# A start in another order: cond as one row, row 0's first weights in other pieces, transfers and two engines' work reordered

## The chip, the core and the metric

The kernel runs on one core of a Trainium2 chip. Its time is device microseconds of one execution; lower is better. Everything is in f32, and all weights and inputs come from HBM in each execution.

## The reference

There are B = 8 rows of S = 256 positions and D = 128 channels, and 8 experts. `cond` is an 8 x 8 table: one score for each row and expert.

```
layer 0:  e = argmax(cond[b])
          x1 = x + Wdown[e] (silu(Wup[e] x + bup) * (Wgate[e] x + bgate)) + bdown      (256 hidden)
layer 1:  two best experts k of cond[b], weights w_k from the softmax, normalised
          y  = x1 + shared_mlp(x1) + sum_k w_k expert_k(x1)
          mlp(x) = down (gelu(gate x) * (up x))                                        (512 hidden)
```

Row b thus needs one expert's weights in layer 0 (`w0`, 773 columns x 128 partitions: 5 of biases, 256 up, 256 gate, 256 down) and two in layer 1 (`w1`, 1536 columns each), chosen by `cond`, and the shared ones (1536 columns) once for all rows.

## The kernel before, in words

The five engines run lists of instructions that are written out by hand; semaphores tie them together. x lies with its channels on the partitions, so a weight matrix of 128x128 is the stationary operand and a row's 256 positions stream past it.

**Products.** Layer 0 of rows 0 and 1 multiplies in plain f32, straight from the weights as loaded (`up0_first`, L760; `gate0_first_rows`, L771; `down0_first`, L780). All else is done with operands split in two fp32r parts: `hi` is the value rounded (a cast, mostly on ScalarE), `lo` is the rest (value minus hi, a subtraction, mostly on GpSimd, for hidden values on VectorE). Each product is then three: hi x hi, lo x hi, hi x lo (`product3`, L740). So each weight that arrives passes ScalarE and then GpSimd before TensorE can use it.

**Order.** Layer 1 of a row has six steps of 256 hidden columns: two of the shared MLP (k = 0), two of the first expert (k = 1), two of the second (k = 2). TensorE's gate and up products run two steps ahead of the down products (LAG, L52). Between the steps of row b stand the parts of layer 0 of row b + 2 (AHEAD, L54): its gate and up after step 1 (`up0`), its down after step 5. ScalarE, GpSimd and VectorE have such lists too (each engine's `layer1`): what they do at which step is set by the tables W0_AT and W1_AT (L62, L64) and by the conditions in the code for the first row.

**The start.** SP issues the transfers in one order: `cond` as an 8 x 8 table for routing; `cond` spread to all 128 partitions (for the softmax); shared's first piece; then, once VectorE has found the experts (`routed`), row 0's `w0` in two pieces (`load0_first`, L279: biases, up and gate; then down), row 1's `w0`, shared's second piece, half of the gate and up columns of row 0's first expert (called expert 1 here), shared's third, the rest of expert 1, x, row 2's `w0`, expert 2. x of the first two rows comes on ScalarE's queue. Meanwhile TensorE does 12 bf16 products that nothing reads (`keep_warm`, L882). VectorE does the softmax's small steps, of which ScalarE does the exponential; ScalarE also loads three tables of functions (Exp, Silu, Gelu/Tanh). Expert 2's gate and up columns (1024) are rounded by ScalarE in one instruction and split by GpSimd in one (`rest_w1`, L348).

## Time and profile before

| | us |
|---|---|
| median of 3 runs (127.77 to 129.56) | 127.91 |
| the profiled execution | 128.25 |
| its span | 126.4 |
| TensorE busy | 121.7 (96%) |
| ScalarE busy | 100.5 (80%) |
| VectorE busy | 90.2 (71%) |
| GpSimd busy | 87.1 (69%) |

The granted clock of TensorE was 0.999 on average. PE is TensorE, PEld its weight loads, DVE is VectorE, ACT is ScalarE, POOL is GpSimd, SPq the sequencer of SyncE that issues transfers. In a timeline, the number after the start is how long the record lasts; matmuls overlap, so their pace is read from the distance of their starts. A bracket at the end of a row is the idle time of the engine before it and what ended it. TensorE had no other idle time of its own than at the start of the program.

### The profile page before, as it was taken

The numbers are of one execution on the slowest core, as the hardware profiler recorded it, in microseconds if no ns is written. First come the engines' busy times: TensorE is split into PE (matmuls) and PEld (weight loads), VectorE is DVE, ScalarE is ACT, GpSimd is POOL, SyncE is SP. The second block draws the span as 40 slices with busy tenths as digits, with TensorE's granted clock in tenths as the row PEclk, the third lists the DMA queues.
The fourth block names the chain that finished last, engine by engine and source line by source line (L and its number), as shares of the span: only waits on it lengthen the run. The fifth ranks groups of instructions, "written<-read, shape, count | busy, mean of one in ns | idle before, by whom it ended". The sixth has DMA issues, their size and how long they took to land.

```text
span 126.4 us, 2834 instructions
## 1 busy us (share of the span) xinstructions
PE 121.7 (96%) x1008; PEld 116.7 (92%) x1008; DVE 90.2 (71%) x176; ACT 100.5 (80%) x187; POOL 87.1 (69%) x76
## 2 busy tenths in 40 slices
PE   7969999999999999999999999999999999999991
PEld 2259999999999999999999999999999999999991
DVE  1375895997729974798739974698639975758591
ACT  4388999998679977998779977998769966985660
POOL 0121999999977995699587995699566971597000
PEclk9999999999999999999999999999999999999999
DMA  3789998495495029700783029300780010001001
GB/s 89 209 253 342 424 418 352 134 309 198 132 339 196 0 71 341 258 0 0 265 278 127 0 48 350 150 0 5 243 296 0 5 44 3 0 0 42 5 0 42
DMA packets 5934, 18.85 MB, mean 149 GB/s; under 512 B 800, under 2 KB 1952, under 8 KB 5920
## 3 DMA queue, kind: packets, MB, share of 16 engines
q1 hardware_dynamic: 5776, 18.41, 41.5%
q10 hardware_dynamic: 144, 0.26, 0.8%
q8 instruction: 8, 0.13, 0.5%
q14 instruction: 6, 0.05, 0.1%
HBM read 17.62 MB, written 1.05 MB: 148 GB/s over the span
## 4 chain that ended last, share of the span: by engine, by line
PE 91%; DMA 4%; DVE 1%; ACT 1%; SPq 1%; issue 1%; ACTq 0%
PE up_ps L742 11%; PE up_ps L746 11%; PE up_ps L743 11%; PE gate_ps L746 10%; PE gate_ps L742 10%; PE gate_ps L743 10%; PE out_ps L746 9%; PE out_ps L742 9%; PE out_ps L743 9%; DMA w_raw<-w 3%; PE up_ps L765 1%; DMA route_sb<-cond 1%; PE out_ps L786 1%; PE up_ps L786 1%; PE gate_ps L774 1%; ACT silu L460 1%
## 5 line engine op out<-in xcount | busy, mean ns | idle before, releaser
L351 POOL TENSOR_TENSOR w_lo<-w_raw,w_hi 128x512 fp32r<-128x512 f32 (+1 forms) x31 | 56.5, 1844 | 10.4 <-ACT w_hi L452 10.2
L663 DVE SCALAR_TENSOR_TENSOR up_ps<-gelu_h,mix,up_ps 128x512 f32<-128x512 f32 x31 | 23.4, 754 | 23.4 <-PE up_ps L746 22.4
L481 ACT ACTIVATE gelu_h<-gate_ps 128x512 f32<-128x512 f32 (+1 forms) x49 | 28.9, 592 | 10.3 <-PE gate_ps L746 10.1
L742 PE MATMUL up_ps<-x_hi,w_hi 128*128 128x256 f32 x107 | 29.6, 277 | 0.0
L743 PE MATMUL gate_ps<-x_hi,w_lo 128*128 128x256 f32 x107 | 29.5, 276 | 0.0
L746 PE MATMUL gate_ps<-x_lo,w_hi 128*128 128x256 f32 x107 | 29.5, 276 | 0.0
L742 PE MATMUL gate_ps<-x_hi,w_hi 128*128 128x256 f32 x107 | 29.5, 276 | 0.0
L743 PE MATMUL up_ps<-x_hi,w_lo 128*128 128x256 f32 x107 | 29.5, 276 | 0.0
L746 PE MATMUL up_ps<-x_lo,w_hi 128*128 128x256 f32 x107 | 29.5, 276 | 0.0
L679 DVE TENSOR_TENSOR h_lo<-up_ps,h_hi 128x512 fp32r<-128x512 f32 x42 | 28.7, 684 | 0.1
L452 ACT CAST w_hi<-w_raw 128x512 fp32r<-128x512 f32 (+1 forms) x31 | 26.0, 841 | 2.1 <-PE out_ps L746 2.1
L488 ACT CAST h_hi<-up_ps 128x512 fp32r<-128x512 f32 x42 | 24.5, 583 | 0.5 <-DVE up_ps L663 0.4
L746 PE MATMUL out_ps<-h_lo,w_hi 128*128 128x256 f32 x86 | 23.9, 278 | 0.0
L743 PE MATMUL out_ps<-h_hi,w_lo 128*128 128x256 f32 x86 | 23.7, 276 | 0.0
L742 PE MATMUL out_ps<-h_hi,w_hi 128*128 128x256 f32 x86 | 23.7, 276 | 0.0
L742 PEld LDWEIGHTS up_ps<-x_hi,w_hi 128*128 128x128 f32 x107 | 20.1, 188 | 0.1
L743 PEld LDWEIGHTS up_ps<-x_hi,w_lo 128*128 128x128 f32 x107 | 20.1, 188 | 0.0
L746 PEld LDWEIGHTS up_ps<-x_lo,w_hi 128*128 128x128 f32 x107 | 20.1, 188 | 0.0
L746 PEld LDWEIGHTS gate_ps<-x_lo,w_hi 128*128 128x128 f32 x107 | 20.1, 188 | 0.0
L742 PEld LDWEIGHTS gate_ps<-x_hi,w_hi 128*128 128x128 f32 x107 | 20.1, 188 | 0.0
L743 PEld LDWEIGHTS gate_ps<-x_hi,w_lo 128*128 128x128 f32 x107 | 20.1, 188 | 0.0
L746 PEld LDWEIGHTS out_ps<-h_lo,w_hi 128*128 128x128 f32 x86 | 16.1, 188 | 0.1
(100 smaller groups left out, 196.0 us busy)
## 6 DMA issues: line engine op xcount, KB each, us to landing
w_raw<-w SPq DMA_DIRECT2D x15, 768.0 KB, 4.8
w_raw<-w SPq DMA_DIRECT2D x7, 386.5 KB, 5.6
out_t<-x SPq DMA_DIRECT2D x8, 128.0 KB, 4.3
w_raw<-shared SPq DMA_DIRECT2D x3, 256.0 KB, 5.0
w_raw<-w SPq DMA_DIRECT2D x1, 512.0 KB, 6.4
x<-x_t SPq DMA_DIRECT2D x1, 512.0 KB, 7.9
w_raw<-w SPq DMA_DIRECT2D x1, 258.5 KB, 3.3
x<-x_t ACTq DMA_DIRECT2D x1, 256.0 KB, 2.8
```

The costliest lines, as they stand in the source:

```text
L351: nc.gpsimd.tensor_tensor(w1_lo[k][:, lo:hi], w1_raw[k][odd][:, lo:hi], w1_hi[k][:, lo:hi].bitcast(F32), ALU.subtract).then_inc(w1_split[k ...
L452: nc.scalar.copy(w1_hi[k][:, lo:hi], w1_raw[k][odd][:, lo:hi]).then_inc(w1_hi_done, 1)
L460: nc.scalar.activation(chunk(silu0[b], c), up0_at(b, c), ACT.Silu, bias=bias0(b, c)).then_inc(silu0_first, 1)
L481: nc.scalar.activation(gelu_h[s % H_RING][:, cols], gate1_ps[s % GATE_RING][:, cols], ACT.Gelu_apprx_tanh).then_inc(gelu_done, 1)
L488: nc.scalar.copy(h_hi[slot(n)][:, cols], h_at(s, parts)[:, cols]).then_inc(h_hi_done, 1)
L663: ins = nc.vector.scalar_tensor_tensor(h_at(s, parts)[:, cols], gelu_h[r][:, cols], mix[:, bass.ds(b * TOP_K + k - 1, 1)], up, ALU.mult, A ...
L679: nc.vector.tensor_tensor(h_lo[r][:, cols], h_at(s, parts)[:, cols], h_hi[r][:, cols].bitcast(F32), ALU.subtract).then_inc(h_lo_done, 1)
L742: nc.tensor.matmul(out, w_hi, m_hi, start=start, stop=False)
L743: nc.tensor.matmul(out, w_lo, m_hi, start=False, stop=False)
L746: return nc.tensor.matmul(out, w_hi, m_lo, start=False, stop=stop)
L765: last = nc.tensor.matmul(up0_at(b, c), raw0(b)[:, cols], row(x, b), start=True, stop=True)
L786: last = nc.tensor.matmul(out0_at(b), raw0(b)[:, cols], chunk(h0_at(b), c), start=c == 0, stop=c == C0 - 1)
```

## The change

It edits the start, and two things after it:

- `cond` for the softmax comes as one row of 64 numbers, on ScalarE's queue ahead of x, and TensorE spreads it to 128 partitions of PSUM by a product with ones (`spread_cond`), between 4 and 6 warm-up products (12 before).
- Row 0's `w0` comes as biases and up (261 columns), then gate and down (512); the gate's products wait for the second piece.
- shared's second piece is issued before row 1's `w0`.
- ScalarE does the exponential before it rounds shared's first piece, and rounds expert 1's second quarter after its first hidden values.
- Expert 2's gate and up columns are rounded and split in two halves of 512; GpSimd does its down part, x1 of row 1 and the second half in another order.
- In every row, GpSimd splits `w0` of row b + 2 ahead of what W1_AT sets for that step.
- GpSimd's first sigmoid waits for VectorE's low part of x1 instead of its split of shared's second piece.

```diff
-WARM = 12
+WARM_BEFORE, WARM = 4, 6
...
+        cond_ps = gate1_ps[1]
...
             sp.dma_start(route_sb[:, :], cond.rearrange("(b e) -> b e", e=E)).then_inc(route_loaded, 16)
-            sp.dma_start(cond_sb[:, :, :].rearrange("p b e -> p (b e)"),
-                         cond.partition_broadcast(P)).then_inc(cond_loaded, 16)
...
-                sp.dma_start(raw0(0)[:, 0:DOWN0], w[:, 0:DOWN0]).then_inc(w0_in_loaded, 16)
-                sp.dma_start(raw0(0)[:, DOWN0:W0], w[:, DOWN0:W0]).then_inc(w0_loaded[0], 16)
+                sp.dma_start(raw0(0)[:, 0:GATE0], w[:, 0:GATE0]).then_inc(w0_in_loaded, 16)
+                sp.dma_start(raw0(0)[:, GATE0:W0], w[:, GATE0:W0]).then_inc(w0_loaded[0], 16)
...
             load0_first(first)
+            load_shared(1)
             load0(1)
-            load_shared(1)
             load1_first(first)
...
+            def rest_w1_second(n):
+                lo, hi = W1_FIRST[n]
+                pool.wait_ge(w1_hi_second[n], 1)
+                nc.gpsimd.tensor_tensor(w1_lo[2][:, lo:hi], w1_raw[2][0][:, lo:hi], w1_hi[2][:, lo:hi].bitcast(F32),
+                                        ALU.subtract).then_inc(w1_second_split[n], 1)
...
-                pieces = b * len(W1_AT) + len(W1_AT) - 1
+                pieces = b * len(W1_AT) + len(W1_AT) - 2
                 for s in range(STEPS):
                     if first and s == 1:
+                        rest_w1_second(1)
+                        rest_x1(1)
                         rest_w1(*W1_AT[0][:2], pieces, 0)
-                    elif s in W1_AT and not (first and s == 0):
+                    if s in W0_AT and with0 and not (first and s == 0):
+                        rest_w0(b + AHEAD, W0_AT[s])
+                    if s in W1_AT and not (first and s < 2):
...
-                    if s in W0_AT and with0 and not (first and s == 0):
-                        rest_w0(b + AHEAD, W0_AT[s])
...
-                    if s == X_LO_AT and residual:
+                    if s == X_LO_AT and residual and not first:
                         rest_x1(b + 1)
...
             halve_bias(1)
-            pool.wait_ge(shared_split[1], 1)
+            pool.wait_ge(x1_lo_done, 1)
             sigmoid(1)
...
             rest_w0(AHEAD, 0)
-            rest_w1(2, 0, 1, 0)
-            rest_w1(1, 1, 2, 0)
+            rest_w1_second(0)
+            rest_w1(1, 1, 1, 0)
             layer1(0, 0, first=True)
...
+            act.dma_start(cond_row[:, :], cond.rearrange("(o n) -> o n", o=1)).then_inc(cond_loaded, 16)
             act.dma_start(x[:, 0:AHEAD * S], x_piece(0)).then_inc(x_loaded[0], 16)
...
+            def round_w1_second(n):
+                lo, hi = W1_FIRST[n]
+                act.wait_ge(w1_loaded[2][0], 16)
+                nc.scalar.copy(w1_hi[2][:, lo:hi], w1_raw[2][0][:, lo:hi]).then_inc(w1_hi_second[n], 1)
...
                     if first and s == 0:
+                        round_w1_first(1)
                         round_x(AHEAD)
-                        round_w0(AHEAD, 0)
...
                     if first and s == 1:
-                        round_w1(0, 0, 2, 0, first=True)
+                        round_w0(AHEAD, 0)
+                        round_w1_second(0)
                         round_w1(0, 0, 1, 1, first=True)
                     elif first and s == 2:
+                        round_w1_second(1)
                         round_w1(0, 0, 2, 1, first=True)
...
-            round_shared(0)
             act.wait_ge(top_d_done, 1)
             nc.scalar.activation(top_e[:, :, :], top_d[:, :, :], ACT.Exp).then_inc(top_e_done, 1)
+            round_shared(0)
...
             gelu(0, 0)
-            round_w1_first(1)
             layer1(0, 0, first=True)
...
-            dve.wait_ge(cond_loaded, 16)
+            dve.wait_ge(cond_spread, 1)
             for b in range(B - 1):
-                nc.vector.max(top_v[:, b, :], cond_sb[:, b, :])
+                nc.vector.max(top_v[:, b, :], cond_ps[:, b * E:(b + 1) * E])
...
             def gate0_first_rows(b):
+                pe.wait_ge(w0_loaded[b], 16)
...
-                elif k == 1 and b == 0:
+                elif b == 0 and k == 1:
                     pe.wait_ge(w1_first_split, half + 1)
+                elif b == 0:
+                    pe.wait_ge(w1_second_split[half], 1)
...
+            def spread_cond():
+                pe.wait_ge(cond_loaded, 16)
+                nc.tensor.matmul(cond_ps[:, 0:B * E], nc.const_aps.tensor(1.0, (1, P), F32), cond_row[:, :],
+                                 start=True, stop=True).then_inc(cond_spread, 1)
+
+            keep_warm(WARM_BEFORE)
+            spread_cond()
             keep_warm(WARM)
```

SP's queue at the program's start, behind the table for routing; ISA and TENSOR_LOAD are steps of the address, `w1_raw0_0` holds shared's weights, `w0_raw1` row 1's. Before:

```order
L257 DMA cond_sb<-cond 128x64
L262 DMA w1_raw0_0<-shared 128x512
L271 TENSOR_LOAD top_i [waits routed]
L271 ISA x2
L282 ISA
L282 DMA w0_raw0<-w0 128x517
L283 ISA
L283 DMA w0_raw0<-w0 128x256
L271 TENSOR_LOAD top_i [waits routed]
L271 ISA x2
L277 ISA
L277 DMA w0_raw1<-w0 128x773
```

Now:

```order
L264 DMA w1_raw0_0<-shared 128x512
L273 TENSOR_LOAD top_i [waits routed]
L273 ISA x2
L284 ISA
L284 DMA w0_raw0<-w0 128x261
L285 ISA
L285 DMA w0_raw0<-w0 128x512
L264 DMA w1_raw0_0<-shared 128x512
L273 TENSOR_LOAD top_i [waits routed]
L273 ISA x2
L279 ISA
L279 DMA w0_raw1<-w0 128x773
```

The 128x64 spread of cond is gone (the table for routing stands ahead of these rows in both), row 0's pieces are 261 and 512 columns wide, and shared's second piece stands before row 1's 773 columns.

ScalarE in the third step of row 0's layer 1, from the rounding of row 1's x1 to tanh for row 2. Before:

```order
L492 CAST x1_hi<-x1 128x256 [waits x1_done]
L481 ACTIVATE gelu_h1_0<-gate1_ps1 128x512 [waits gate1_ready]
L488 CAST h1_hi2<-up1_ps2 128x512 [waits h_done]
L452 CAST w1_hi2<-w1_raw2_0 128x512
L443 CAST w0_hi<-w0_raw2 128x256
L468 ACTIVATE tanh0<-up0_ps,half_bup0 128x256 [waits up0_ready,bias0_ready]
```

Now:

```order
L503 CAST x1_hi<-x1 128x256 [waits x1_done]
L492 ACTIVATE gelu_h1_0<-gate1_ps1 128x512 [waits gate1_ready]
L499 CAST h1_hi2<-up1_ps2 128x512 [waits h_done]
L514 CAST w1_hi2<-w1_raw2_0 128x512 [waits w1_loaded2_0]
L463 CAST w1_hi2<-w1_raw2_0 128x512
L454 CAST w0_hi<-w0_raw2 128x256
L479 ACTIVATE tanh0<-up0_ps,half_bup0 128x256 [waits up0_ready,bias0_ready]
```

The second half of expert 2's gate and up (512 columns) stands between the hidden values' rounding and expert 2's down part; it was part of the 1024 columns ahead of the first row here.

GpSimd at the passage from row 0 to row 1 of layer 1 (`w1_lo2` is expert 2's low part, `w0_lo` that of layer 0, here row 3's). Before:

```order
L351 TENSOR_TENSOR w1_lo1<-w1_raw1_1,w1_hi1 128x512 [waits w1_hi_done]
L351 TENSOR_TENSOR w1_lo2<-w1_raw2_1,w1_hi2 128x512 [waits w1_hi_done]
L339 TENSOR_TENSOR w0_lo<-w0_raw3,w0_hi 128x512 [waits w0_hi_done]
L370 TENSOR_SCALAR half_bup0<-w0_raw3 128x2 [waits x1_done,w0_loaded3]
L339 TENSOR_TENSOR w0_lo<-w0_raw3,w0_hi 128x256 [waits w0_hi_done]
```

Now:

```order
L353 TENSOR_TENSOR w1_lo1<-w1_raw1_1,w1_hi1 128x512 [waits w1_hi_done]
L341 TENSOR_TENSOR w0_lo<-w0_raw3,w0_hi 128x512 [waits w0_hi_done]
L353 TENSOR_TENSOR w1_lo2<-w1_raw2_1,w1_hi2 128x512 [waits w1_hi_done]
L378 TENSOR_SCALAR half_bup0<-w0_raw3 128x2 [waits x1_done,w0_loaded3]
L341 TENSOR_TENSOR w0_lo<-w0_raw3,w0_hi 128x256 [waits w0_hi_done]
```

Row 3's up and gate columns are split ahead of expert 2's down part instead of behind it.

## Rows read from the trace of the kernel before

**Rows 1.** The page, parts 1 and 4: busy us (share) xinstructions; the chain by engine.

```profile
PE 121.7 (96%) x1008; PEld 116.7 (92%) x1008; DVE 90.2 (71%) x176; ACT 100.5 (80%) x187; POOL 87.1 (69%) x76
PE 91%; DMA 4%; DVE 1%; ACT 1%; SPq 1%; issue 1%; ACTq 0%
```

**Rows 2.** Waits of TensorE: engine line waited for, us in total, times, longest us.

```profile
PE up_ps L765 <- DMA w_raw<-w: 0.9, 1, 0.9
PE out_ps L786 <- DVE h_first L631: 0.3, 1, 0.3
```

**Rows 3.** The chain of waits in order of time: start us, us, what.

```profile
0.73 1.35 DMA route_sb<-cond
3.49 3.34 DMA w_raw<-w
6.96 0.69 PE up_ps L765 x2
7.74 0.85 ACT silu L460 x2
8.62 0.49 DVE h_first L631
9.25 1.10 PE out_ps L786 x4
...
34.12 0.32 PE up_ps L742
34.67 0.11 PE up_ps L742
```

**Rows 4.** Timelines: start us, us, engine line op out<-in xcount [idle before <-releaser].

```profile
0.76 5.28 PE L887 MATMUL out_ps<-const-bfloat16-1.0 128*128 128x512 bf16 x12 [0.76 <-PEq L939]
10.19 1.03 PE L765 MATMUL up_ps<-x,w_raw 128*128 128x256 f32 x4
11.05 1.03 PE L774 MATMUL gate_ps<-x,w_raw 128*128 128x256 f32 x4
24.39 0.28 PE L742 MATMUL out_ps<-h_hi_apart,w_hi 128*128 128x256 f32 x1
5.13 0.62 ACT L536 CAST w_hi<-w_raw 128x512 fp32r<-128x512 f32 x1 [2.72 <-DMA w_raw<-shared]
5.92 1.28 ACT L543 ACT_TABLE_LOAD   x1
10.54 0.62 ACT L536 CAST w_hi<-w_raw 128x512 fp32r<-128x512 f32 x1 [0.45 <-DMA w_raw<-shared]
23.08 0.68 DVE L679 TENSOR_TENSOR h_lo_apart<-up_ps,h_hi_apart 128x512 fp32r<-128x512 f32 x1
9.69 0.21 POOL L370 TENSOR_SCALAR half_bup<-w_raw 128x2 f32<-128x2 f32 x1 [2.60 <-DMA w_raw<-w]
32.70 1.29 POOL L339 TENSOR_TENSOR w_lo<-w_raw,w_hi 128x512 fp32r<-128x512 f32 x1
```

**Rows 5.** Timeline of SP's queue, 1 to 6 us.

```profile
1.20 0.37 SPq L257 DMA_DIRECT2D cond_sb<-cond  x1
1.62 0.42 SPq L262 DMA_DIRECT2D w_raw<-shared  x1
4.02 0.34 SPq L283 DMA_DIRECT2D w_raw<-w  x1
5.16 0.34 SPq L277 DMA_DIRECT2D w_raw<-w  x1
5.54 0.43 SPq L262 DMA_DIRECT2D w_raw<-shared  x1
```

**Rows 6.** Transfers issued then: engine op xcount, KB, us from issue to landing.

```profile
cond_sb<-cond SPq DMA_DIRECT2D x1, 32.0 KB, 3.3
w_raw<-w SPq DMA_DIRECT2D x1, 128.0 KB, 3.1
```

**Rows 7.** Busy time by stretch, 10.0 to 10.5 us; last: granted clock, DMA share, GB/s.

```profile
10.00:10.50 0.50, 0.50 (x4) 0.45 (x3) 0.11 (x1) 0.10 (x1) 0.00 (x0) 1.00 1.00 324
```

More of the change, by code:

```diff
@@ L81, in sem @@
             return ctx.enter_context(nc.semaphore(name))
-        cond_sb = sb("cond_sb", [P, B, E])
+        cond_row = sb("cond_row", [1, B * E])
         top_v = sb("top_v", [P, B, E])
@@ L218, in program @@
         w1_hi_first = [sem(f"w1_hi_first{n}") for n in range(len(W1_FIRST))]
+        w1_hi_second = [sem(f"w1_hi_second{n}") for n in range(len(W1_FIRST))]
         w1_first_split = sem("w1_first_split")
+        w1_second_split = [sem(f"w1_second_split{n}") for n in range(len(W1_FIRST))]
         w1_hi_done = sem("w1_hi_done")
@@ L232, in program @@
         cond_loaded = sem("cond_loaded")
+        cond_spread = sem("cond_spread")
         route_loaded = sem("route_loaded")
@@ L492, in round_x1, with round_w1_first, round_shared @@
                 nc.scalar.copy(row(x1_hi, b), row(x1, b)).then_inc(x1_hi_done, 1)
+            def round_w1_first(n):
+                lo, hi = W1_FIRST[n]
+                act.wait_ge(w1_loaded[1][0] if n else w1_first_loaded, 16)
+                nc.scalar.copy(w1_hi[1][:, lo:hi], w1_raw[1][0][:, lo:hi]).then_inc(w1_hi_first[n], 1)
+            def round_w1_second(n):
+                lo, hi = W1_FIRST[n]
+                act.wait_ge(w1_loaded[2][0], 16)
+                nc.scalar.copy(w1_hi[2][:, lo:hi], w1_raw[2][0][:, lo:hi]).then_inc(w1_hi_second[n], 1)
+            def round_shared(n):
+                lo, hi = SHARED_PIECES[n]
+                act.wait_ge(shared_loaded[n], 16)
+                nc.scalar.copy(w1_hi[0][:, lo:hi], w1_raw[0][0][:, lo:hi]).then_inc(shared_hi_done[n], 1)
             def layer1(b, odd, first=False, with0=True, last=False, residual=True):
@@ L526, in layer1 @@
                         round_x(b + AHEAD + 1)
-            def round_w1_first(n):
-                lo, hi = W1_FIRST[n]
-                act.wait_ge(w1_loaded[1][0] if n else w1_first_loaded, 16)
-                nc.scalar.copy(w1_hi[1][:, lo:hi], w1_raw[1][0][:, lo:hi]).then_inc(w1_hi_first[n], 1)
-            def round_shared(n):
-                lo, hi = SHARED_PIECES[n]
-                act.wait_ge(shared_loaded[n], 16)
-                nc.scalar.copy(w1_hi[0][:, lo:hi], w1_raw[0][0][:, lo:hi]).then_inc(shared_hi_done[n], 1)
-            round_shared(0)
             act.wait_ge(top_d_done, 1)
             nc.scalar.activation(top_e[:, :, :], top_d[:, :, :], ACT.Exp).then_inc(top_e_done, 1)
+            round_shared(0)
             act.wait_ge(zeroed, 1)
@@ L570, in step @@
                 dve.wait_ge(route_step, steps[0])
-            dve.wait_ge(cond_loaded, 16)
+            dve.wait_ge(cond_spread, 1)
             for b in range(B - 1):
-                nc.vector.max(top_v[:, b, :], cond_sb[:, b, :])
-            step(nc.vector.max(top_v[:, B - 1, :], cond_sb[:, B - 1, :]))
+                nc.vector.max(top_v[:, b, :], cond_ps[:, b * E:(b + 1) * E])
+            step(nc.vector.max(top_v[:, B - 1, :], cond_ps[:, (B - 1) * E:B * E]))
             nc.vector.tensor_tensor(top_d[:, :, :], top_v[:, :, :], top_v[:, :, 0:1].to_broadcast([P, B, E]),
@@ L780, in down0_first @@
             def down0_first(b):
-                pe.wait_ge(w0_loaded[b], 16)
                 for c in range(C0):
@@ L823, in up1 @@
                     pe.wait_ge(shared_split[half], 1)
-                elif k == 1 and b == 0:
+                elif b == 0 and k == 1:
                     pe.wait_ge(w1_first_split, half + 1)
+                elif b == 0:
+                    pe.wait_ge(w1_second_split[half], 1)
                 elif half == 0:
-                    pe.wait_ge(w1_split[k][0], b + 1 if k > 1 else b)
+                    pe.wait_ge(w1_split[k][0], b)
                 if n >= GATE_RING:
```

## The prediction, made before the changed kernel was run

> **What bounds the kernel now.** I read the page first. TensorE is busy 121.7 of 126.4 us, and it has 91% of the chain that ended last [rows 1], so nothing else can set the time for long. Then the waits of TensorE: apart from the start of the program it stands idle by itself only for 0.9 us, for the first weights, and 0.3 us, for row 0's hidden values [rows 2]. What can be won is therefore the time before its stream becomes dense, and small stalls inside.
>
> The chain of waits tells what sets that start: the routing row arrives (1.35 us), the weights of expert 0 for row 0 are issued at 3.49 and land 3.34 us later, TensorE starts at 6.96, ScalarE's two silu pieces run from 7.74, VectorE's product from 8.62, and row 0's down product from 9.25 [rows 3]. Row 1's products start at 10.19, and one unit of theirs (128x256 in plain f32, two passes) takes 0.43 us: four start in the 1.72 us from 10.19, since the two of the gate start at 11.05, 0.86 us on [rows 4]. Row 1's weights were there at 9.69, when GpSimd's first reader of them starts [rows 4]; TensorE came later, so they were not late.
>
> The chain shows one more place, at 34.12: a product takes 0.32 us of it instead of 0.11 [rows 3]. It needs GpSimd's low part of row 3's `w0`, which is computed from 32.70 for 1.29 us, to 33.99 [rows 4]. That is a stall of 0.21 us.
>
> **The time of it.** The profiled execution took 128.25 us, 1.85 more than its span of 126.4; the median of the runs is 127.91. I make the sum in the profiled execution and take it off both.
>
> **cond as one row.** Removed: a transfer of 32 KB in 128 copies, 0.37 us of SP's queue, which landed 3.3 us after its issue at 1.20, at 4.5 [rows 5, 6]. Added: a 256-byte row on ScalarE's queue, ahead of `x`, and one small product on TensorE. No row shows such a product; one 128x512 piece of the warm-up, 0.44 us (12 in 5.28 [rows 4]), bounds it above and a lone unit's share of 0.1 below. The row's landing is bounded by 1.35 us (the routing row, 0.2 KB [rows 3]) and 3.3 us (cond before): cond is spread between 2.4 and 4.4. I take 2.6, from the routing row, which has as many bytes. `x` is issued some 0.4 us later; before, it waited at least 3 us for the weights, so it costs nothing, and is dearer only if it came after 6. The softmax and ScalarE's Exp then end nearly 2 us earlier; before, the Silu table started at 5.92 after the cast of `shared` at 5.13 [rows 4]. With Exp ahead of the cast it still waits for that cast, ends by about 6.5, and stays under the silu. Gain on the path by itself: nothing. It takes 32 KB of small packets away from in front of `shared`, which is issued at 1.20 instead of 1.62 [rows 5].
>
> **Row 0's w0 as up, then the rest.** The wait for routing does not move, so the issue stays at 3.49. The first piece falls from 258.5 KB to 130.5 KB. It can land neither sooner than a 0.2 KB transfer (1.35 us, 4.84) nor later than the larger piece did (3.34 us, 6.83); the row it is nearest to in size, 128 KB, has 3.1 us but stood behind the other [rows 6]. I take 2.5 us: 6.0, and TensorE at 6.15. The rest, 256 KB, ends where all 386.5 KB ended before, 4.02 + 3.1 = 7.1, now with less ahead of it: 7.0. So the up units run 6.15 to 7.0, the gate's follow at once from 7.15, and TensorE's result, no longer ScalarE, releases the product at about 7.8; row 0's down runs from 8.5 to 9.35, against 9.25 to 10.1. So far 0.75 us is won.
>
> **shared's second piece ahead of row 1's w0.** This gives most of it back. SP issued row 1's `w0` (386.5 KB) at 5.16 and `shared`'s piece (256 KB) at 5.54 [rows 5]; they were there at 9.69 and 10.54, the second by ScalarE's cast, which waited 0.45 us for it [rows 4]. Swapped, row 1's `w0` becomes the last of the same bytes. Between row 0's last byte (7.1) and 10.5 these 642.5 KB (658 thousand bytes) came in 3.4 us, 194 thousand a us. At the 324 that all transfers reached from 10.0 to 10.5 [rows 7] they need 2.0 us. So it lands between 9.1 and 10.5. `shared`'s earlier start, cond's absence and the piece issued at 4.4 instead of 5.54 favour earlier; a queue that already had work favours 10.5. The nearest row is 10.5 itself, with the 0.4 to 0.7 us by which the queue before it starts earlier: 9.8. TensorE starts 0.13 us after a landing (6.83 to 6.96 [rows 3]): 9.94 instead of 10.19. **Gain 0.25 us**, of the 0.75.
>
> What fills: `shared`'s second piece is cast from about 9.0 and split by VectorE at 10.6, well before its use, which follows row 1's four units and the first step of layer 1. GpSimd's sigmoid now waits for the low part of x1 rather than for that split; tanh ends near 11.8, so neither binds.
>
> **Expert 2's first split in halves; the orders.** GpSimd has the same elements to split (1024 as 512 + 512) and one more start. TensorE needs only the first half at first, so GpSimd may be 1.3 us later there (half of a 2.4 us split; one of 512 takes 1.29 us [rows 4]). ScalarE casts the second half, 0.52 us, after the first row of its next step, ahead of tanh for row 2. The sigmoid, silu and the low part at 23.08 follow tanh on VectorE. That low part ended at 23.76 for a product at 24.39 [rows 4], a slack of 0.63. With the cast ahead (0.52) and TensorE earlier (0.25) it is short by 0.14; ScalarE can catch up part of it, as its earlier list is shorter by the same cast. Bounds 0 and 0.4; I take **0.10 lost**. In all later rows GpSimd splits `w0` ahead of expert 2's down part: the 0.21 us at 34.12 goes, since its low part is ready about 1.3 us earlier. The down part, 1.3 us later, is wanted a whole `up0` and step later. **Gain 0.21.**
>
> **Sum:** -0.25 - 0.21 + 0.10 = -0.36: 127.9 for the profiled execution and **127.5 us** for the median.
>
> A rule on the first piece. By "DMA: Bandwidth & Descriptors" of the Trainium skill, section "Anatomy of one DMA", a transfer has a fixed part of about 2.0 us and then goes by its bytes at 436 GB/s; that would make the halved piece land after an estimated 2.3 us, and the sum would be the same, since row 1's weights decide. No row here separates the two parts.
>
> **Rivals.**
> 1. *The swap costs more than it brings.* Row 1's `w0` lands at 10.5 or later, as the queue's work before it is the same. Then TensorE starts row 1 at 10.6 to 11.0, 0.45 to 0.8 us later than now; less the 0.21, plus 0.1: +0.3 to +0.7, 128.2 to 128.6. For it: 194 thousand a us is what the queue gave. Against: 0.4 us earlier start and 32 KB less.
> 2. *The whole start is won.* `w0` is there by 9.2, TensorE starts at 9.45: -0.75 - 0.21, less waits of 0.1 to 0.3 for the halves of expert 2 and the low part: 126.8 to 127.2. For it: 324 at 10.0. Against: it needs that rate from 7.1 on, at 2 and 3 KB rows.
> 3. *Slower: the clock.* The twelve warm-up products go at 0.44 us for 512 columns, the lower level of 1.2 GHz, though the page grants 1.00; at 34.67 a 256-column product takes 0.11, the level of 2.4 GHz [rows 3, 4]. Now there are 4, a wait for cond, and 6, which end about 0.6 us earlier, and the real work starts 0.8 us earlier. If it starts at the lower level, each of row 0's six units costs 0.43 more: 2.6 us, less the 0.6 that row 1's weights would have cost anyway: +1.6 in all, 129.5. If row 1's four units are cold too, 1.7 more: 131.2. It decides if the clock rises after about 7.5. For it: a run of before took 129.56. Against: before, the first real unit was already at full pace after a pause of 0.9 us.
>    By "TensorE: Matmul & The Clock Gate" of the Trainium skill, section "The HAM clock gate", the low clock is the default, sustained activity lifts it, and how many products are cold varies from run to run; by that rule the change makes this case likelier. The trace agrees only as to the cold warm-up.
> 4. *The change does not do what it says:* cond arrives late (3.3 us), the warm-up's second part ends near 6.9, and row 0 starts no earlier. Row 1 still starts with its weights: -0.1 to -0.4, inside the forecast.
>
> **How the numbers follow.** Forecast, with rival 4: 50%, 127.2 to 127.8. Rival 1: 20%. Rival 2: 20%. Rival 3: 10%, of which 3 in ten beyond 2%. The median of a few runs moves by some tenths by itself. Leaving out most of the clock's case and the far ends of the others, the range is 126.6 to 128.8. Two per cent, 2.56 us, is about what a measurement of this kernel can tell from no change: faster by that (under 125.35) is beyond every case, 2% for the unforeseen; slower by that (over 130.47) 3% from the clock and 1% for the unforeseen; 94% within.
>
> **What would show it.** TensorE's first unit near 6.15; row 0's down near 8.5; then an idle time of about 0.6 us before row 1's first product, released by a transfer, and that product near 9.9; at about 33.8 no long piece; a wait of a tenth near 24.1 on VectorE's low part. Wrong would be a row 1 that starts after 10.3 or before 9.5, warm-up pace in row 0's units, or a wait for a split of GpSimd between 14 and 24.

## The result and the profile after

Twelve executions of the changed kernel took 127.94 to 131.83 us, median **129.09**; twelve of the kernel before, on the same chip, 127.77 to 129.56, median 127.97. The ratio is 1.0066, with a 95% interval of 1.0042 to 1.009: slower by 0.7%. Medians here and below are of all executions, while ratios and intervals are of those outside the chip's slower state, so the two can differ by some tenths of a per cent. The forecast was 127.5 with a range up to 128.8, so the time lies outside the range and on the other side of the kernel before. The profiled execution took 129.04 us, with a span of 127.1, where before had 128.25 and 126.4.

The page after, parts 1 and 4, answers to [rows 1] (busy us, share, xinstructions; then the chain by engine):

```profile
PE 122.4 (96%) x1008; PEld 117.0 (92%) x1008; DVE 90.7 (71%) x176; ACT 100.4 (79%) x188; POOL 87.3 (69%) x77
PE 81%; DMA 5%; DVE 4%; ACT 3%; issue 2%; SPq 2%
```

TensorE has as many instructions as before and is 0.7 us longer busy. Its share of the chain fell from 91 to 81%: other engines now end waits. The timeline of TensorE over the start (start us, us, line, operation, idle before and its releaser):

```profile
5.83 0.89 PE L782 MATMUL up_ps<-x,w_raw 128*128 128x256 f32 x2
8.36 1.13 PE L804 MATMUL out_ps<-h_first,w_raw 128*128 128x256 f32 x4 [0.22 <-DVE h_first L648]
10.53 1.13 PE L782 MATMUL up_ps<-x,w_raw 128*128 128x256 f32 x4 [1.05 <-DMA w_raw<-w]
11.50 1.03 PE L793 MATMUL gate_ps<-x,w_raw 128*128 128x256 f32 x4
```

The first unit of row 0 starts 1.1 us earlier than in [rows 3], and row 0's down product 0.9. Then TensorE stands idle for 1.05 us until row 1's weights land: row 1 starts at 10.53, against 10.19 in [rows 4] and 9.94 in the forecast. And two of row 1's units now take 0.97 us together (10.53 to 11.50) instead of 0.86.

The chain of waits of after (start us, us, what) names a second place:

```profile
5.78 4.71 DMA w_raw<-w
...
22.01 0.30 ACT w_hi L454
22.32 0.19 ACT tanh L479
...
23.09 0.57 DVE sigmoid L625
...
24.48 0.69 DVE h_lo_apart L696
25.17 0.04 issue
25.21 0.39 PE out_ps L759
```

A TensorE product takes 0.39 us of the chain where 0.11 is usual, because VectorE's low part of the hidden values is late. That is late because of the sigmoid before it, and the sigmoid because of ScalarE's tanh. This is the wait that the prediction put at 0.10. It moves the next two starts by 0.32 us together, over the usual 0.113. The long piece at 34.12 of [rows 3] is gone.

A third difference stands in no wait. In the timeline of after, products of layer 1 start 0.118 us apart behind row 1's first units (34 distances from 12.48 to 16.49 us; mean 0.1178), up to row 1's down product at 16.6. Before has 0.113 there (33 distances from 12.15 to 15.89; 0.1135). The granted clock is 1.00 in both. Below, this is called the slower distance.

By starts of single products, after against before: row 1 +0.35, its first units +0.10, the slower distance +0.15, the wait at 25.2 +0.32, a small one at 27.56 +0.06, the stall at 34 gone -0.21: +0.77. The last product starts at 124.18 against 123.42.

### The profile page after: what moved, and what is told of

Same layout as the page of the kernel before. It is cut to its first block, busy times and chain, and to the rows that moved or that the text cites. A ratio compares the mean times of both kernels' runs of the same rounds, so it can differ in the third digit from the quotient of the medians.

```text
span 127.1 us, 2835 instructions
## 1 busy us (share of the span) xinstructions
PE 122.4 (96%) x1008; PEld 117.0 (92%) x1008; DVE 90.7 (71%) x176; ACT 100.4 (79%) x188; POOL 87.3 (69%) x77
## 3 DMA queue, kind: packets, MB, share of 16 engines
HBM read 17.58 MB, written 1.05 MB: 147 GB/s over the span
## 4 chain that ended last, share of the span: by engine, by line
PE 81%; DMA 5%; DVE 4%; ACT 3%; issue 2%; SPq 2%
PE up_ps L760 10%; PE up_ps L759 10%; PE up_ps L763 10%; PE gate_ps L760 9%; PE gate_ps L763 9%; PE gate_ps L759 9%; PE out_ps L759 8%; PE out_ps L763 8%; PE out_ps L760 8%; DMA w_raw<-w 4%; DMA route_sb<-cond 1%; PE up_ps L782 1%; SPq L273 1%; ACT gelu_h L492 1%; PE gate_ps L793 1%
## 5 line engine op out<-in xcount | busy, mean ns | idle before, releaser
L353 POOL TENSOR_TENSOR w_lo<-w_raw,w_hi 128x512 fp32r<-128x512 f32 (+1 forms) x30 | 54.0, 1824 | 10.4 <-ACT w_hi L463 10.3
L463 ACT CAST w_hi<-w_raw 128x512 fp32r<-128x512 f32 (+1 forms) x30 | 25.1, 836 | 1.8 <-PE out_ps L763 1.8
L341 POOL TENSOR_TENSOR w_lo<-w_raw,w_hi 128x512 fp32r<-128x512 f32 (+1 forms) x12 | 12.1, 1011 | 6.3 <-ACT w_hi L454 6.3
```

Source lines behind the costliest of these rows:

```text
L341: nc.gpsimd.tensor_tensor(w0_lo[:, cols], raw0(b)[:, lo:hi], w0_hi[:, cols].bitcast(F32), ALU.subtract).then_inc(w0_lo_done, 1)
L353: nc.gpsimd.tensor_tensor(w1_lo[k][:, lo:hi], w1_raw[k][odd][:, lo:hi], w1_hi[k][:, lo:hi].bitcast(F32), ALU.subtract).then_inc(w1_split[k ...
L463: nc.scalar.copy(w1_hi[k][:, lo:hi], w1_raw[k][odd][:, lo:hi]).then_inc(w1_hi_done, 1)
```

## The experiments

All medians stand beside runs of the kernel before on the same chip, 127.97 to 128.13 in the six comparisons. "Row 1" is the start of its first product.

### The loads on SP

**swap_only**: the kernel before with

```diff
-            load0(1)
-            load_shared(1)
+            load_shared(1)
+            load0(1)
```

> The kernel before with one edit: shared's second piece is issued ahead of row 1's w0. Theory 'swap': the swap alone explains the loss; row 1's w0, which landed at 9.66, lands near 10.5 and row 1 starts near 10.6 instead of 10.19, so the median is 0.4 us longer (about 128.4) and the single runs scatter as those of the change do. Rival 'halves': the swap only uses a slack, the loss is in expert 2's halves near 25 us; then this kernel is within 0.1 us of before.

128.22 us, ratio 1.003 (0.9996 to 1.0063); row 1 at 9.76, weights there at 9.44. The interval holds both theories' times.

**swap_back**: the change with these two lines as before.

> The change, but with row 1's w0 ahead of shared's second piece again. Theory 'swap': row 1's w0 lands at 9.2 to 9.6, row 1 starts near 9.5, 1.0 us sooner than in the change; some of it is lost again to the wait near 25 us (0.2 to 0.4): 128.1 to 128.5 median. Rival 'clock or warm-up': row 1's start does not move by more than 0.3 us, and the median stays near 129.

128.58 us, 1.0033 (1.0004 to 1.0062); row 1 at 9.51, 0.4 us sooner than forecast with the swap, and yet slower than before. **row1_same_expert** keeps the swap and leaves out the reading of row 1's expert, so that row 1's layer 0 computes with row 0's expert:

```diff
             load_shared(1)
-            load0(1)
+            sp.dma_start(raw0(1)[:, :], w0_of(first)).then_inc(w0_loaded[1], 16)
```

> The change, but row 1's w0 is issued with row 0's expert, so SP does not read row 1's expert first (row 1's layer 0 thus uses the wrong expert; as much is loaded and computed). Its issue comes at 5.0 instead of 5.78, right behind shared's second piece. Theory 'dry queue': in the change the transfers fall to some 95 GB/s between 7.0 and 8.0 us because this issue came late; now the dip goes and row 1's w0 lands near 9.5 to 9.8, the median is 0.5 to 0.8 us under the change's. Rival 'bytes': it lands as late as what is ahead of it makes it, 10.3 to 10.5, and the time stays near 129.0.

128.74 us, 1.004 (1.0001 to 1.0078). Row 1's weights are issued at 4.97 instead of 5.78. Busy time by stretch (last three numbers: granted clock, DMA share, GB/s), first of after, then of this kernel:

```profile
7.00:7.50 0.50, 0.50 (x3) 0.47 (x3) 0.00 (x0) 0.50 (x2) 0.00 (x0) 1.00 1.02 99
7.50:8.00 0.50, 0.50 (x3) 0.20 (x2) 0.18 (x1) 0.48 (x2) 0.00 (x0) 1.00 0.53 93
```

```profile
7.00:7.50 0.50, 0.50 (x4) 0.45 (x3) 0.04 (x1) 0.11 (x1) 0.00 (x0) 1.00 1.14 381
7.50:8.00 0.50, 0.50 (x4) 0.42 (x4) 0.00 (x0) 0.50 (x2) 0.00 (x0) 1.00 0.83 334
```

Between 7 and 8 us the transfers of after fell to under 100 GB/s. SP spends 0.8 us, from 5.00 to 5.78, on reading row 1's expert and setting the address; with work in the queue in time the dip is gone, and the weights land at 9.3. So the dip comes from a queue that ran dry. That the dip made the weights late is likely and not shown: change_again, below, issues them at 5.66, has a dip to 138 and 155 GB/s too, and has them at 9.60. The median is 0.35 us under the change's, and the two intervals overlap; most of the loss is still there, so the late weights are not the main one.

### The parts one by one

**cond_only**: the kernel before with cond as one row and `WARM_BEFORE, WARM = 4, 6`. **up_only**: the kernel before with these lines, and with the wait for the second piece ahead of the gate's products:

```diff
-                sp.dma_start(raw0(0)[:, 0:DOWN0], w[:, 0:DOWN0]).then_inc(w0_in_loaded, 16)
-                sp.dma_start(raw0(0)[:, DOWN0:W0], w[:, DOWN0:W0]).then_inc(w0_loaded[0], 16)
+                sp.dma_start(raw0(0)[:, 0:GATE0], w[:, 0:GATE0]).then_inc(w0_in_loaded, 16)
+                sp.dma_start(raw0(0)[:, GATE0:W0], w[:, GATE0:W0]).then_inc(w0_loaded[0], 16)
```

> The kernel before with one part of the change: cond as one row spread by a product, with 4 and 6 warm-up products instead of 12. Theory 'cond': this part alone makes TensorE go at 0.118 instead of 0.113 us a product from 12 to 18 us and costs 0.2 to 0.3 us: 128.2 to 128.4. Rival 'early weights': the slower pace comes from the transfers of the new order, and cond's part changes nothing: 127.9 to 128.0, pace 0.113.

> The kernel before with one part of the change: row 0's w0 comes as up (261 columns), then gate and down (512). Theory 'row 1 decides': row 0 starts 0.5 us sooner but row 1's w0 still lands near 9.5, so at most 0.3 us is won: 127.6 to 127.9, pace 0.113. Rival 'early weights': the pace of 12 to 18 us becomes 0.118 here and the median is no better than before or 0.2 us longer.

127.83 (0.9974; 0.9941 to 1.0008) and 127.86 (0.9972; 0.9933 to 1.0011): neither interval parts the kernel from no change. Row 1 starts at 9.64 and 9.43; up_only's profile gives the start back at new gaps before products at 18.99 (0.90 us) and 24.72 (0.28).

**pool_only**: the kernel before, GpSimd splitting layer 0's weights first in rows 1 on:

```diff
+                    if s in W0_AT and with0 and not first:
+                        rest_w0(b + AHEAD, W0_AT[s])
                     if first and s == 1:
...
-                    if s in W0_AT and with0 and not (first and s == 0):
+                    if s in W0_AT and with0 and first and s:
                         rest_w0(b + AHEAD, W0_AT[s])
```

> The kernel before with one edit: GpSimd splits w0 of row b + 2 ahead of the part that the table sets for the same step, in every row but the first. Theory: the stall of 0.21 us at 34 us goes and nothing else moves: 127.75 median, 0.2 us under before. Rival: the stall moves to the next thing that GpSimd does later (expert 2's down part): no change.

127.72 (1.0007; 0.9969 to 1.0045). The long piece near 34 is gone. Seven of its twelve executions lie from 127.55 to 127.73 and four from 128.93 to 129.55, hence the wide interval. The profiled one, with a span of 125.8, is of the first group; no profile shows what sets the second.

**no_halves**: the change with expert 2's first split whole again, ScalarE's rounding and TensorE's wait included; the lines of GpSimd are shown.

```diff
-                        rest_w1_second(1)
                         rest_x1(1)
...
-            rest_w1_second(0)
-            rest_w1(1, 1, 1, 0)
+            rest_w1(2, 0, 1, 0)
+            rest_w1(1, 1, 2, 0)
```

> The change, but expert 2's first gate and up columns are rounded and split whole (1024 columns) as before. Theory 'halves': the wait of 0.32 us at 25.2 us, where TensorE wants the low part of hidden values that VectorE makes after tanh for row 2, is gone, and the median is 0.2 to 0.4 us under the change's, near 128.8. Rival: ScalarE's list before tanh is as long either way (only the place of one cast differs), so the wait stays or another, for GpSimd's whole split near 21.8, takes its place: no change, 129.1.

129.0 (1.0082; 1.0053 to 1.0112). The wait at 25.2 is gone, and one of 0.54 stands before a product at 21.56, for GpSimd's whole split. With the change's order the halves trade one wait for another.

**back_warm_12**: swap_back with two warm-up products more (`4, 8`).

> The change with row 1's w0 ahead of shared's second piece (as swap_back) and with 4 and 8 warm-up products, 12 in all as before. Theory 'warm-up': the pace from 12 to 18 us returns to 0.113 and the median is 0.2 to 0.4 us under swap_back's 128.58. Rival 'warm-up is no matter': pace 0.118, 128.5.

128.24 (1.0021; 0.999 to 1.0052); row 1 at 9.40, and the slower distance from 26.27 to 44.07. Its interval overlaps that of swap_back, so it does not settle whether the two products more matter.

### Where the loss is

None of the parts so far costs all of it. **order_only** is the rest alone: the kernel before with expert 2's halves and the new order on GpSimd and ScalarE, without cond's row, the new pieces of row 0 and the swap.

> The kernel before with the fourth and fifth part of the change alone: expert 2's halves and the new order on GpSimd and ScalarE; cond as a broadcast, row 0's w0 as it was, row 1's w0 ahead of shared's second piece. Theory A (the order makes its own wait near 24 to 25 us by late low parts of h0, +0.3 us, takes the stall of 0.2 at 34 away, and the rest of the loss is the late w0 of row 1 and the slower pace of TensorE): row 1 near 9.9 to 10.2, a wait of 0.2 to 0.4 between 23 and 26 us, none at 34, median 127.9 to 128.2. Rival B (the slower pace of 0.118 us a product comes from this order and not from the start of row 1): the pace shows here too, median 128.1 to 128.7. Rival C (the order is as good as its aim, the wait comes only with the earlier start): no wait near 24, 127.6 to 127.8.

**128.95** us, 1.0044 (1.0021 to 1.0068): two thirds of the change's loss by the ratio, more by the median. Its counterparts, the kernel before with the other parts, are **pool_cond** (pool_only and cond_only together), **pool_cond_up** (and up_only), and **swap_pool_cond_up** (and the swap: all of the change but the halves and row 0's order).

> The kernel before with the two parts that measured no loss alone: GpSimd splits the w0 of row b+2 ahead of the w1 piece, in rows 1 on, and cond comes as one row that TensorE spreads, with 4 and 6 warm-up products. Theory A (parts off each other's way add up): row 0 near 6.4, row 1 near 9.6, no stall at 34, median 127.4 to 127.6. Rival B (an earlier start of rows 0 and 1 is given back at a later wait for ScalarE or VectorE): 127.7 to 127.9. Rival C (it starts the slower pace): 128.1 to 128.5.

> As pool_cond, and row 0's w0 as up, then the rest. That is the change without the swap of the two loads, without expert 2's halves, and without the new order in row 0. Theory A (an earlier start ends at waits of 0.3 to 0.9 us between 18 and 25 us, since ScalarE's and GpSimd's order of row 0 is what bounds there): row 0 near 5.8, row 1 near 9.4, waits of 0.5 to 1.2 us together between 17 and 26, median 127.6 to 127.9, no better than pool_cond. Rival B (the starts add up): 127.2 to 127.4. Rival C (slower pace): 128.0 to 128.6.

> pool_cond_up with shared's second piece ahead of row 1's w0, that is the whole change but expert 2's halves and the order of row 0. Theory A (the swap costs the late landing of row 1's w0, beside an early row 0, of 0.2 to 0.7 us): row 1 starts at 9.9 to 10.6 against 9.76, median 127.9 to 128.4. Rival B (the swap costs nothing by itself): 127.6 to 127.8.

| kernel | median us | ratio (95%) | row 1 |
|---|---|---|---|
| pool_cond | 127.93 | 1.0011 (0.9968 to 1.0054) | 9.73 |
| pool_cond_up | 127.71 | 0.9979 (0.9942 to 1.0016) | 9.76 |
| swap_pool_cond_up | 127.80 | 1.0004 (0.9969 to 1.0039) | 9.70 |
| the change | 129.09 | 1.0066 (1.0042 to 1.009) | 10.53 |

What is added in the last line, the halves and row 0's order, costs 0.6% by the ratios (0.8 us), or 1.3 us by the medians. The swap costs about 0.3% by the ratios in each of three pairs (swap_only against before, swap_pool_cond_up against pool_cond_up, the change against swap_back), but no pair shows it clear of noise. pool_cond_up, with six executions, is the best seen, 0.2 to 0.3% under before, which its interval doesn't part from no change.

The timeline of ScalarE shows what the order does. Before, then order_only:

```profile
17.09 1.57 ACT L452 CAST w_hi<-w_raw 128x1024 fp32r<-128x1024 f32 x2
18.71 0.41 ACT L492 CAST x_hi<-x 128x256 fp32r<-128x256 f32 x1
...
20.80 0.85 ACT L468 ACTIVATE tanh<-up_ps,half_bup 128x256 f32<-128x256 f32 x2
```

```profile
14.93 0.63 ACT L507 CAST w_hi<-w_raw 128x512 fp32r<-128x512 f32 x1
...
17.93 0.62 ACT L462 CAST w_hi<-w_raw 128x512 fp32r<-128x512 f32 x1
18.88 0.41 ACT L502 CAST x_hi<-x 128x256 fp32r<-128x256 f32 x1 [0.33 <-DVE x L659]
...
21.50 0.85 ACT L478 ACTIVATE tanh<-up_ps,half_bup 128x256 f32<-128x256 f32 x2
```

The cast at 14.93 (`round_w1_first(1)`) stood before row 0's first step until now, in time that ScalarE had free; now it stands in the busy stretch. It pushes row 2's cast of `w0` back, and later ScalarE waits 0.33 us for VectorE's residual of row 1, which ends at 18.85 instead of 18.67 (why is shown in the last section). Tanh for row 2 comes 0.70 us later in the timeline, though row 1 started 0.35 earlier: 1.05 us later for the work it feeds. Half of this, 0.52, is there already when ScalarE rounds row 1's x1 (18.88 against 18.71); the other half is the cast of expert 2's second half at 20.67, which the prediction counted.

**order_no_halves** takes the halves out of order_only; **act_only** is the kernel before with ScalarE's order alone (the exponential ahead of shared's first cast, not shown, and these lines):

```diff
                     if first and s == 0:
+                        round_w1_first(1)
                         round_x(AHEAD)
-                        round_w0(AHEAD, 0)
...
                     if first and s == 1:
+                        round_w0(AHEAD, 0)
                         round_w1(0, 0, 2, 0, first=True)
...
             gelu(0, 0)
-            round_w1_first(1)
             layer1(0, 0, first=True)
```

> The kernel before with the new order of GpSimd and ScalarE and without expert 2's halves. Theory A (the order of row 0 costs, since ScalarE then waits 0.3 us for VectorE's residual near 18.9 and has the tanh of row 2 0.5 to 0.7 us later; the halves are beside the point): a wait of 0.3 to 0.5 between 20 and 26 us and 128.3 to 129.0. Rival B (the halves cost, by the moved cast and the split that they add): no wait, 127.6 to 128.0.

> The kernel before with ScalarE's order in row 0 alone: its first cast of shared behind the exponential, the second cast of w1's first expert behind row 0's first cast of h, row 2's w0 one step later. GpSimd as before, no halves. Theory A (this is what costs): row 2's tanh 0.5 us later than the start of row 1 asks, a wait of 0.2 to 0.5 between 16 and 26 us, median 128.2 to 128.9. Rival B (it takes GpSimd's order too, which asks for row 2's w0 and x1 in another order): 127.8 to 128.0.

128.29 (1.0014; 0.9985 to 1.0042) and **128.6** (1.0038; 1.0011 to 1.0065; all ten from 128.37 to 128.88). ScalarE's order alone costs 0.4% (0.6 us by the medians). In act_only's timeline GpSimd waits twice for ScalarE, which before it did not, and TensorE pays for it:

```profile
15.69 1.28 POOL L357 TENSOR_TENSOR w_lo<-w_raw,w_hi 128x512 fp32r<-128x512 f32 x1 [0.37 <-ACT w_hi L497]
...
17.64 1.30 POOL L339 TENSOR_TENSOR w_lo<-w_raw,w_hi 128x512 fp32r<-128x512 f32 x1 [0.33 <-ACT w_hi L443]
```

```profile
21.35 0.38 PE L741 MATMUL gate_ps<-x_hi,w_hi 128*128 128x256 f32 x1 [0.34 <-POOL w_lo L351]
```

By starts, this wait and the late product behind it move all that follows by 0.62 us. order_no_halves has the same wait at 21.50; it also has GpSimd's new order, without the stall at 34, and its interval does not part it from no change. So ScalarE's order costs by itself, GpSimd's takes a part of it back, and with the halves the wait at 21.5 becomes the one near 24.

**both** is swap_back with row 2's tanh ahead of the three casts that stood before it, **order_tanh_early** the same in order_only:

```diff
+                    if first and s == TANH_AT:
+                        half_tanh(AHEAD)
                     if first and s == 1:
...
-                    if s == TANH_AT and with0:
+                    if s == TANH_AT and with0 and not first:
```

> The change with row 1's w0 ahead of shared's second piece again, and with ScalarE's tanh of row 2 one step of work earlier than the change has it (ahead of the cast of row 2's w0 and expert 2's first half). Theory A (the wait near 24 us stands for the tanh behind the cast, as its chain says): that wait goes, -0.3 to -0.4 us against the change with the load order put back, median 128.1 to 128.3 with the slower pace, 127.5 to 127.8 without. Rival B (the cast that now comes later makes GpSimd's split and so a TensorE wait late instead): a wait of 0.3 to 0.5 in its place within 4 us, 128.4 to 128.7.

> order_only with ScalarE's tanh of row 2 moved ahead of the second half of expert 2's first split. Theory A (the wait of 0.32 at 24.49 stands for the tanh, and the slower pace from 26.9 to 44.8 follows on it): wait and pace gone or replaced by one of 0.2 to 0.4 near 23, median 127.9 to 128.3 against 128.95. Rival B (order and pace have no part in each other): 128.6 or more.

both: 128.14 (1.0009; 0.998 to 1.0038), 0.4 less than swap_back; the distance at 24.6 shrank from 0.42 to 0.18, and one of 0.43 came at 22.87 for expert 2. order_tanh_early: 130.55 from four executions. Its profile has the same trade (0.43 at 24.82 for expert 2), but its time settles nothing, as the clock fell in it (last section).

### Is it the same in each execution?

**change_again** and **order_again** are the change and order_only, profiled a second time.

> The change itself, profiled a second time. Theory A (the landing of row 1's w0 and the slower pace differ from one execution to the next, and the median of the change is made of both): row 1 starts somewhere between 9.7 and 10.6, the wait of 0.3 near 24 to 25 us is there again, a slower pace in other places than the first time, 128.4 to 129.3. Rival B (they are the kernel's own): row 1 at 10.5 within 0.1, slower pace from row 1's start to 18.3 alone, 129.0.

> order_only profiled a second time. Theory A (the late slower pace of TensorE comes and goes between executions): none from 26.9 to 44.8 and an execution of 128.1 to 128.5, or one with it again and 128.9 to 129.1. Rival B (it is the kernel's own): again from 26.9 to 44.8.

128.72 (1.0055; 1.0006 to 1.0104; profiled 128.74) and 128.7 (1.0059; 1.0028 to 1.009; profiled 128.10). In both, row 1's weights were in time. The first lines are of change_again, then of order_again:

```profile
9.73 1.04 PE L782 MATMUL up_ps<-x,w_raw 128*128 128x256 f32 x4
...
26.62 0.28 PE L760 MATMUL out_ps<-h_hi,w_lo 128*128 128x256 f32 x1
26.74 0.28 PE L763 MATMUL out_ps<-h_lo,w_hi 128*128 128x256 f32 x1
26.86 0.28 PE L759 MATMUL out_ps<-h_hi,w_hi 128*128 128x256 f32 x1
26.98 0.28 PE L760 MATMUL out_ps<-h_hi,w_lo 128*128 128x256 f32 x1
27.09 0.28 PE L763 MATMUL out_ps<-h_lo,w_hi 128*128 128x256 f32 x1
27.21 0.28 PE L759 MATMUL gate_ps<-x_hi,w_hi 128*128 128x256 f32 x1
```

```profile
9.75 1.03 PE L781 MATMUL up_ps<-x,w_raw 128*128 128x256 f32 x4
...
26.62 0.28 PE L759 MATMUL out_ps<-h_hi,w_lo 128*128 128x256 f32 x1
26.74 0.28 PE L762 MATMUL out_ps<-h_lo,w_hi 128*128 128x256 f32 x1
26.85 0.28 PE L758 MATMUL out_ps<-h_hi,w_hi 128*128 128x256 f32 x1
26.97 0.28 PE L759 MATMUL out_ps<-h_hi,w_lo 128*128 128x256 f32 x1
27.08 0.28 PE L762 MATMUL out_ps<-h_lo,w_hi 128*128 128x256 f32 x1
27.19 0.28 PE L758 MATMUL gate_ps<-x_hi,w_hi 128*128 128x256 f32 x1
```

Both had a distance of 0.41 before a product at 24.26 or 24.27, and one of 0.16 or 0.17 before the product at 26.62. From there the first kernel goes on at 0.118 us a product and the second at 0.1135. Busy time by stretch of the two (PE first, with its count) says how long it lasts:

```profile
27.00:44.00 17.00, 17.00 (x147) 17.00 (x146) 13.10 (x24) 14.59 (x28) 15.60 (x13) 1.00 0.55 188
```

```profile
27.00:44.00 17.00, 17.00 (x152) 17.00 (x151) 13.55 (x25) 14.86 (x29) 15.99 (x13) 1.00 0.56 189
```

In the same 17 us, both fully busy at a granted clock of 1.00, the one makes 147 products and the other 152: five products, 0.6 us. That is the difference of the profiled times, 128.74 and 128.10.

The two also start row 1 alike, at 9.73 and 9.75, though order_again has none of the change's edits to the start.

## Why the prediction was wrong

- **Row 0's start: right.** Forecast 6.15 and 8.5, measured 5.83 and 8.36. The first piece landed 2.1 us after its issue, where 2.5 was taken; in nine of the ten profiles with this piece it took 2.1 to 2.3, in row1_same_expert 2.95. By "DMA: Bandwidth & Descriptors" of the Trainium skill, section "Anatomy of one DMA", which gives its fit for transfers that GpSimd issues, an estimate was 2.3; this transfer, on SP's queue, agrees with it within 0.2 us. The routing row does not: it landed after 1.35 us in all [rows 3], less than the fixed part of 2.0, and there the measurement decides.
- **Row 1's `w0`: near the forecast in the mean, wide in the spread.** The forecast was 9.8, in 9.1 to 10.5. The same loads landed it at 10.49 (after), 9.60 (change_again), 10.03 (no_halves) and 9.66 (swap_pool_cond_up). The first is rival 1's landing. The sum of landings left out that SP first reads row 1's expert, so that the queue runs dry.
- **The gain of 0.25 at row 1's start: not seen.** It was counted from 10.19, one profile's value. The six profiles with the loads and the warm-up of before have row 1 at 9.75 to 10.19, 9.97 in the mean (before, pool_only, order_only, order_again, act_only, order_no_halves); the four with those of the change at 9.70 to 10.53, 10.01 in the mean (after, change_again, no_halves, swap_pool_cond_up). Row 0 starts 0.9 us earlier in the mean of the same profiles (5.85 against 6.75), and none of it reaches row 1.
- **The stall at 34: right.** It went in every kernel with GpSimd's new order of rows 1 on, 0.20 us by the starts.
- **The wait near 24: the step that failed.** The prediction took 0.10 us, with bounds of 0 and 0.4: tanh 0.52 us later for one cast, with slack of 0.63, "as its earlier list is shorter by the same cast". It is not shorter where it matters: `round_w1_first(1)` was moved into the list that leads to tanh, and a wait of 0.33 for VectorE's residual follows on it, so that ScalarE was another 0.52 us late (order_only) and caught up nothing. Measured were distances of 0.41 (change_again) and 0.32 (after) where 0.113 is usual, and products behind are late again: 0.47 and 0.37 lost in all, against 0.10. The edit was costed as a change of expert 2's halves; the reordered casts of ScalarE in row 0 had no term of their own, and act_only shows that they cost 0.4% alone.
- **The slower distance: not in the prediction.** It adds 0.15 us in after and 0.6 in change_again.
- **The clock, rival 3:** met in small. In change_again and in the kernel **both**, row 0's first three products run at half pace, which the prediction named as a sign of being wrong; row 0's down product then starts at 8.77 and 8.74 instead of 8.36 (last section). In change_again row 1's weights came at 9.60 anyway, so of row 1's start at 9.73 the clock can have cost only some 0.1 us (an estimate from these two times), and in after row 0's down product was not late: it is not what slowed the change.

With the measured terms, change_again against before: row 1's start -0.45, wait at 24.3 and its trail +0.47, the slower distance +0.62, stall at 34 -0.20: +0.44, where the last products differ by +0.47 (123.89 against 123.42). Without the slower distance this execution would have taken an estimated 128.1 us, as long as the kernel before in the median, and that is what order_again, the change's order without its other parts, shows at 128.10 us. So three things made the change slower than forecast: the gain at row 1's start is not there in the mean, the order of row 0 costs more at 24.3 than the stall at 34 gives back, and the slower distance comes on top.

What stays open is why the slower distance comes in one execution and not in another. It started in one of two places. One is row 1's first units: in the 19 profiles other than order_tanh_early's, the six in which these took 1.10 to 1.13 us (five of them released by a transfer, one not) had it from there to row 1's down product, near 16 to 17 us, and the 13 with 1.03 or 1.04 never did. The other is a distance of 0.16 to 0.19 us, instead of 0.113, at an out product near 26 to 29 us: of the eight profiles with one five had it for some 18 us afterwards, and none of the twelve others did. All eight have the new order of row 0 and expert 2's halves. That this small stall starts it is therefore likely and not shown: no kernel took away the stall alone.

## What to carry over

When an edit moves work on a side engine, write out that engine's whole list between the last point where it had time to spare and the consumer, and count every moved instruction and every wait that loses its cover, not only the piece that the edit is about. A start won early is worth only what the next wait lets through: 0.9 us at row 0 left nothing at row 1. Take the start that a gain is counted from out of several profiles, as one kernel's own start scattered by 0.4 us here. Undo the parts in groups early: here the part without a term of its own held most of the loss, and single profiles of the same order differed by 0.6 us for a reason that no wait shows.

## What the runs showed of the hardware

- **TensorE showed two distances for the same products**, 0.1135 and 0.118 us for 256 columns in the same order from the same places, at a granted clock of 1.00, for up to 18 us, in some executions of a kernel and not in others.
- **VectorE waits for GpSimd where both read SBUF.** VectorE's low part of `x`, two inputs of 256 columns, took 0.54 us before and 0.92 in order_only:

```profile
15.45 1.30 POOL L357 TENSOR_TENSOR w_lo<-w_raw,w_hi 128x512 fp32r<-128x512 f32 x1
16.48 0.54 DVE L672 TENSOR_TENSOR x_lo<-x,x_hi 128x256 fp32r<-128x256 f32 x1
```

```profile
15.64 1.28 POOL L359 TENSOR_TENSOR w_lo<-w_raw,w_hi 128x512 fp32r<-128x512 f32 x1 [0.44 <-ACT w_hi L507]
16.28 0.92 DVE L688 TENSOR_TENSOR x_lo<-x,x_hi 128x256 fp32r<-128x256 f32 x1
```

  In both it ended 0.27 or 0.28 us after GpSimd's instruction (16.75 and 16.92), whenever it had begun. With GpSimd idle, at 10.89 in order_only, the same instruction for row 0 took 0.43. That is why the residual behind it came 0.18 us later in order_only, and ScalarE waited for it. "SBUF — State Buffer" of the Trainium skill, section "Who interferes with whom", says that an instruction of VectorE with two SBUF inputs contends with one of GpSimd that reads SBUF, over ports that are an exclusive lock; the trace agrees, with GpSimd's begun first.
- **The clock can fall in the pause before row 0.** order_tanh_early's profiled execution took 130.86 us. Its twelve warm-up products ran in 4.11 us instead of 5.28, TensorE then stood idle for 2.01 us, and the real work began at half the clock. The timeline, then the busy time by stretch (granted clock third from the end):

```profile
0.76 4.11 PE L907 MATMUL out_ps<-const-bfloat16-1.0 128*128 128x512 bf16 x12 [0.76 <-PEq L959]
6.88 1.15 PE L783 MATMUL up_ps<-x,w_raw 128*128 128x256 f32 x2 [2.01 <-DMA w_raw<-w]
```

```profile
8.00:10.00 2.00, 2.00 (x7) 1.48 (x5) 0.15 (x1) 1.54 (x3) 0.21 (x1) 0.50 1.02 300
```

  That is 0.50, the level of 1.2 GHz, and row 1 started at 11.64, some 1.8 us later than in order_only; rival 3 had put the slower units at 2.6 us, 0.6 of it hidden. It met a kernel with the warm-up of before, not the new one. By "TensorE: Matmul & The Clock Gate" of the Trainium skill, section "What's actually happening", the throttled clock is the default and returns after idling; the trace agrees.
- **The clock can still be low when row 0 begins.** In change_again TensorE went from its last warm-up product to row 0 without a pause, and the starts of row 0's first products are 0.56, 0.43, 0.43 and 0.31 us apart, then 0.22 as usual. The granted clock of the profile reads 1.00 there, so the low level shows only in the distances:

```profile
5.79 1.20 PE L782 MATMUL up_ps<-x,w_raw 128*128 128x256 f32 x2
6.78 0.90 PE L782 MATMUL gate_ps<-x,w_raw 128*128 128x256 f32 x2
...
8.77 1.13 PE L804 MATMUL out_ps<-h_first,w_raw 128*128 128x256 f32 x4 [0.22 <-DVE h_first L648]
```

  In the profile of the kernel **both**, row 1's weights were there at 9.09 and row 1 started at 9.71, behind row 0's down product: there the low clock costs row 1 an estimated 0.4 us, the difference between 8.74 and the 8.36 of after.
